# A two-way state-space scan rewritten from a loop over sequences into a rolling program

**Profiler page.** The page is one execution under the profiler, slowest core; times in us unless marked ns, Lnnn a source line. Parts: engine busy times, 40 slices in busy tenths (PEclk is TensorE's granted clock), DMA queues, the critical chain, the costliest instruction groups (busy, mean ns, idle before and its releaser), DMA issues. The chain is left out here.

```text
span 8469.3 us, 123982 instructions
## 1 busy us (share of the span) xinstructions
PE 6094.0 (72%) x46161; PEld 3016.1 (36%) x46352; DVE 4274.2 (50%) x6846; ACT 3054.3 (36%) x6729; POOL 1907.5 (23%) x1689
## 2 busy tenths in 40 slices
PE   5557567876678876665789997777776666677677
PEld 3445251115432222222345443443443333344343
DVE  4324436653357647888544444444445555444444
ACT  1002323553335614433112223553543333354453
POOL 0112042113232104444110001432420000242341
PEclk6558677887778987877868878998997777899898
DMA  1001013211111000000032221111100000110110
GB/s 42 4 32 46 22 55 77 66 53 52 57 54 39 26 14 0 0 0 0 7 60 51 51 50 29 37 30 41 37 23 7 0 0 0 36 38 24 45 39 23
DMA packets 261149, 269.25 MB, mean 32 GB/s; under 512 B 113472, under 2 KB 190657, under 8 KB 258689
## 3 DMA queue, kind: packets, MB, share of 16 engines
q1 hardware_dynamic: 250368, 240.70, 11.0%
q0 software_dynamic: 10240, 21.25, 0.8%
HBM read 123.03 MB, written 71.66 MB: 23 GB/s over the span
## 5 line engine op out<-in xcount | busy, mean ns | idle before, releaser
L2170 PE MATMUL ps<-s_l2b_hc,ident 128*128 128x512 f32 x512 | 362.2, 847 | 331.9 <-DVE s_l2b_hc L2333 331.9
L1942 DVE TENSOR_REDUCE s_l3l_negmax<-ps 128x4 f32<-128x512 f32 x256 | 175.0, 684 | 743.3 <-PE ps L1783 743.3
L2118 POOL TENSOR_TENSOR s_l2b_Bx<-s_l2b_du,s_l2b_B 128x512 f32<-128x512 f32 x256 | 406.6, 1610 | 473.9 <-ACT s_l2b_B L2240 411.0
L1783 PE MATMUL ps<-s_l3l_qk 64*64 64x64 f32 (+1 forms) x5632 | 298.0, 256 | 287.1 <-DMA s_l3l_qk<-s_l3l_rope 267.9
L1873 ACT ACTIVATE s_l3l_probs<-ps,s_l3l_biases,s_l3l_q_inverse 128x128 f32<-128x128 f32 x1024 | 455.6, 462 | 53.0 <-DVE s_l3l_biases L1944 52.6
L2325 DVE TENSOR_TENSOR_SCAN s_l2b_state<-s_l2b_decay,s_l2b_Bx 128x512 f32<-128x512 f32 x256 | 390.0, 1563 | 155.2 <-ACT s_l2b_decay L2246 113.3
L1721 POOL TENSOR_TENSOR s_l3l_probs<-s_l3l_probs,s_l3l_inverse 128x512 f32<-128x512 f32 x256 | 267.1, 1043 | 828.6 <-DVE s_l3l_inverse L1923 828.4
L1745 PE MATMUL ps<-s_l3l_hs,s_l3l_wqk 128*128 128x512 f32 x512 | 304.3, 702 | 177.8 <-DVE s_l3l_prod L1897 95.4
L1057 DVE TENSOR_REDUCE s_L3a_negmax<-ps 128x1 f32<-128x128 f32 (+3 forms) x512 | 236.2, 488 | 345.6 <-PE ps L893 343.1
L638 DVE TENSOR_REDUCE s_L1a_negmax<-ps 128x1 f32<-128x512 f32 x512 | 316.6, 682 | 149.0 <-PE ps L501 148.2
L1035 ACT ACTIVATE s_L3a_pt<-ps 128x256 f32<-128x256 f32 (+3 forms) x512 | 195.3, 434 | 513.3 <-PE ps L893 511.5
(11 more groups left out here) (654 smaller groups left out, 14161.8 us busy)
## 6 DMA issues: line engine op xcount, KB each, us to landing
s_l3l_qk<-s_l3l_rope SPq DMA_DIRECT2D x1024, 64.0 KB
scratch_rope<-s_L3a_rope SPq DMA_DIRECT2D x32, 512.0 KB, 2.8
ks<-scratch_parts SPq DMA_DIRECT2D x384, 32.0 KB
s_L3a_qs<-scratch_rope SPq DMA_DIRECT2D x64, 128.0 KB
ks<-scratch_rope SPq DMA_DIRECT2D x64, 128.0 KB
s_L0e_slots<-scratch_sent SPq DMA_DIRECT2D x16, 396.0 KB, 5.6
s_L1e_slots<-scratch_sent SPq DMA_DIRECT2D x16, 396.0 KB, 5.7
scratch_square<-s_L1a_rows SPq DMA_DIRECT2D x24, 256.0 KB, 3.0
```

Source lines behind the costliest of these rows:

```text
L1783: mm = pe.matmul(out[rows, P * k + at:P * k + at + size], t["qk"][rows, b % 2, c, 64 * m:64 * m + 64], t["qk"][rows, b % 2, 4 + c, key:key ...
L2118: pool.tensor_tensor(t["Bx"][:, n % 2, k, :], t["du"][:, b % 2, k, :], t["B"][:, n % 2, :], ALU.mult).then_inc(s["bx_ready"], 1)
L2170: pe.matmul(ps[:, 4 + k, :], g["ident"][:, :], t["hc"][:, n % 2, k, :], start=(n == 0), stop=(n == STATES - 1)).then_inc(s["summed"], 1)
```

**Starting point.**

| what | value |
|---|---|
| time of three runs, median | 8472.45 us |
| span of the profiled execution | 8469.3 us |
| instructions | 123982 |
| TensorE busy | 6094.0 us (72%) |
| VectorE busy | 4274.2 us (50%) |
| ScalarE busy | 3054.3 us (36%) |
| GpSimd busy | 1907.5 us (23%) |

**Task.**

```python
zxbcdt = u @ W_in.T                       # z 256, xBC 256 + 4*64, dt 2*4
dt = softplus(concat(dt_fwd, dt_bwd[:, ::-1]) + dt_bias)
xBC = silu(conv1d(xBC, conv_w, 7 taps, centred, per channel) + conv_b)
def step(state, ins):                     # forwards, and on the reversed sequence; 4 heads of 64, 64 states
    x_t, dt_t, B_t, C_t = ins
    ex = exp(A[None, :, None, None] * dt_t[:, :, None, None])
    state = state * ex + x_t[..., None] * B_t[:, :, None, :]
    y_t = sum(state * C_t[:, :, None, :], axis=-1)
    return (state, y_t)
# each direction's y is moved on by one token
diag = repeat(einsum('bld,hd->blh', x_og, fc_D_w) + Dp, 64)
y = y_fw + y_bw + x_og * diag
rms = sqrt(mean(y * y) + 1e-5)
y = norm_w * (y / rms) * silu(z)
return einsum('ble,de->bld', y, W_out)
```

**Patch.** The stage is unrolled. Step sizes of all eight sequences are made once, four sequences on the rows of one tile, three copies each; the running sums are split into three bf16 parts (`parts`), so one bf16 product with a 0/1 matrix (`pickb`) spreads a row. The 1e30 masks are gone: GpSimd zeroes the wrong half of the diagonal tiles of `G` (`affine_select`) and the product clamps `E` at 1. Channel tiles 2 and 3 are convolved by seven TensorE products with diagonal weights; tiles 0 and 1 stay on VectorE. A unit is a pair of heads of one direction; four units make a sequence. Its two heads write the lower and upper 64 partitions of one bank, and both directions share that bank, shifted by one column. In unit q of sequence b, side work of b-1 and b+1 runs through two banks (6 and 7). GpSimd applies the gate. The old bodies, shown above, go; the added lines, cut:

```diff
+    WIDE = 10 * P
+    SLOT = [{0: 0, 1: 4 * P, 3: 7 * P, 2: 8 * P}, {3: 0, 2: 4 * P, 0: 7 * P, 1: 8 * P}]
+    GRAMS = [(0, (0,)), (0, (1, 3)), (0, (2,)), (1, (3,)), (1, (2, 0)), (1, (1,))]
+    ROWS3 = 96
...
+    def reach(d, st):
+        return (st * P, T) if d == 0 else (0, (st + 1) * P)
+    def width(d, st):
+        lo, hi = reach(d, st)
+        return hi - lo
+    def entering(b):
+        return [("in", b, k) for k in (2, 3, 0, 1)]
+    def leaving(b, what):
+        return [(what, b, k) for k in range(2)] if what == "fc" else [(what, b)]
+    def side_work(b, q):
+        items, following = [], b + 1 < BATCH
+        if q == 0:
+            items += leaving(b - 1, "fc") if b else []
+            items += entering(b + 1) if following else []
+        if q == 1:
+            items += leaving(b - 1, "mean") if b else []
+            items += [("conv", b + 1, k) for k in (2, 3)] if following else []
+        if q == 2 and following:
+            items += [("z", b + 1, k) for k in range(2)]
+        if q == 3:
+            items += leaving(b - 1, "out") if b else []
+            items += grams(b + 1) if following else []
+        return items
+    def grams(b):
+        return [("gram", b, n) for n in range(len(GRAMS))] + [("turn", b, k) for k in range(2)]
+    FIRST = entering(0) + [("conv", 0, 2), ("conv", 0, 3), ("z", 0, 0), ("z", 0, 1)] + grams(0) + [("cols", 0)]
+    LAST = leaving(BATCH - 1, "fc") + leaving(BATCH - 1, "mean") + leaving(BATCH - 1, "out")
+    def order():
+        yield from FIRST
+        for b in range(BATCH):
+            for q in range(4):
+                yield from side_work(b, q)
+        yield from LAST
+    place = {item: (6 + n % 2, n // 2) for n, item in enumerate(order())}
...
+            def mask(b):
+                for n in range(len(GRAMS)):
+                    taken(pool, ("gram", b, n))
+                for d in range(2):
+                    for st in range(4):
+                        at = SLOT[d][st] + (0 if d == 0 else st * P)
+                        tile = t["G"][:, b % 2, d, at:at + P]
+                        sign = 1 if d == 0 else -1
+                        pool.affine_select(out=tile, in_=tile, compare_op=ALU.is_ge, fill=0.0, base=0, pattern=[[sign, P]], channel_multiplier=-sign).then_inc(s["masked"], 1)
+            def gate(b):
+                pool.wait_ge(s["sq_ready"], START + b + 1)
+                for k in range(2):
+                    taken(pool, ("z", b, k))
+                    pool.tensor_tensor(t["y"][:, k, :], t["y"][:, k, :], t["silu_z"][:, b % 2, k, :], ALU.mult).then_inc(s["gated"], 1)
...
+            def side(item):
+                bank, n = place[item]
+                pe.wait_ge(s[f"taken{bank}"], START + n)
+                what, b = item[:2]
+                out = ps[:, bank, :]
+                tokens = h[:, b * T:(b + 1) * T]
+                xbc = t["xbc"][:, b % 2, :, :]
+                if what == "in":
+                    mm = pe.matmul(out, t["in_w"][:, item[2], :], tokens, start=True, stop=True)
+                elif what == "z":
+                    mm = pe.matmul(out, t["in_w"][:, 4 + item[2], :], tokens, start=True, stop=True)
+                elif what == "conv":
+                    k = item[2]
+                    taken(pe, ("in", b, k))
+                    for tap in range(7):
+                        mm = pe.matmul(out, t["taps"][:, k - 2, tap, :], t["padded"][:, k, tap:tap + T], start=(tap == 0), stop=(tap == 6))
+                elif what == "gram":
+                    d, sts = GRAMS[item[2]]
+                    for k in (2, 3):
+                        taken(pe, ("conv", b, k))
+                    rows, at = slice(64 * d, 64 * d + 64), 0
+                    for st in sts:
+                        lo, hi = reach(d, st)
+                        mm = pe.matmul(out[:, at:at + hi - lo], xbc[rows, 2, st * P:(st + 1) * P], xbc[rows, 3, lo:hi], start=True, stop=True)
+                        at += hi - lo
...
+            def picks(U):
+                b, d, k = unit(U)
+                pe.wait_ge(s["e_ready"], START + max(2 * (U - 1), 0))
+                for odd in range(2):
+                    head = 8 * (b % 4) + 4 * d + 2 * k + odd
+                    pe.matmul(ps[:, 2 * (U % 2) + odd, :], t["pickb"][:, head, :], t["parts"][:, b // 4, :], start=True, stop=True).then_inc(s["picked"], 1)
+            def values(U):
+                b, d, k = unit(U)
+                pe.wait_ge(s["m_ready"], START + 2 * U + 2)
+                if U % 4 == 0:
+                    for half in range(2):
+                        taken(pe, ("turn", b, half))
+                if d == 0:
+                    pe.wait_ge(s["y_made"], START + max(2 * (b - 1) + k + 1, 0))
+                for n, st in enumerate(range(4) if d == 0 else range(3, -1, -1)):
+                    lo, hi = reach(d, st)
+                    at = 1 + SLOT[d][st]
+                    for odd in range(2):
+                        rows = slice(64 * odd, 64 * odd + 64)
+                        if d == 1:
+                            out, moving = ps[rows, 4 + k, 0:hi - 1], t["E"][:, U % 2, odd, at + 1:at + hi]
+                        elif st == 0:
+                            out, moving = ps[rows, 4 + k, 0:T], t["E"][:, U % 2, odd, 0:T]
+                        else:
+                            out, moving = ps[rows, 4 + k, lo + 1:T], t["E"][:, U % 2, odd, at:at + T - lo - 1]
+                        mm = pe.matmul(out, t["xT"][:, b % 2, k, st, rows], moving, start=(d == 0 and n == 0), stop=(d == 1 and n == 3))
+                mm.then_inc(s["pv_done"], 1)
+            for half in range(2):
+                for p in range(4):
+                    mm = pe.matmul(ps[:, half, :], t["dt_w"][:, p, :], h[:, (4 * half + p) * T:(4 * half + p + 1) * T], start=(p == 0), stop=(p == 3))
+                mm.then_inc(s["dt_summed"], 1)
+            for item in FIRST:
+                side(item)
+            pe.wait_ge(s["parts_ready"], START + 1)
+            picks(0)
+            for U in range(UNITS_ALL):
+                if U + 1 < UNITS_ALL:
+                    picks(U + 1)
+                if U:
+                    values(U - 1)
+                for item in side_work(*divmod(U, 4)):
+                    side(item)
+            values(UNITS_ALL - 1)
+            for item in LAST:
+                side(item)
...
+            def take(item):
+                what, b = item[:2]
+                if what not in ("in", "z", "conv", "gram"):
+                    return
+                out = ready(act, item)
+                if what == "in":
+                    k = item[2]
...
+                    taken_by(act.activation(t["padded"][:, k, 3:3 + T], out, ACT.Copy), item)
...
+            def exponentials(U):
+                b, d, k = unit(U)
+                act.wait_ge(s["pv_done"], START + max(U - 1, 0))
+                for odd in range(2):
+                    act.wait_ge(s["picked"], START + 2 * U + odd + 1)
+                    for n, st in enumerate(range(4)):
+                        lo, hi = reach(d, st)
+                        at, tile = 1 + SLOT[d][st], 4 * (b // 4) + st
+                        head = 8 * (b % 4) + 4 * d + 2 * k + odd
+                        bias, sign = (t["ncols"], 1.0) if d == 0 else (t["cols"], -1.0)
+                        ins = act.activation(t["E"][:, U % 2, odd, at:at + hi - lo], ps[:, 2 * (U % 2) + odd, lo:hi], ACT.Exp, bias=bias[:, tile, head:head + 1], scale=sign)
+                    ins.then_inc(s["e_ready"], 1)
...
+            for U in range(UNITS_ALL):
+                b, q = divmod(U, 4)
+                exponentials(U)
+                if q == 0:
+                    for item in side_work(b, 0):
+                        take(item)
+                    if b:
+                        squares(b - 1)
+                if q == 2:
+                    if b:
+                        deviation(b - 1)
+                    if b + 1 < BATCH:
+                        for k in (2, 3):
+                            take(("conv", b + 1, k))
+                        convolved(b + 1)
+                        for item in side_work(b, 2):
+                            take(item)
+                if q == 3:
+                    for item in side_work(b, 3):
+                        take(item)
+            squares(BATCH - 1)
+            deviation(BATCH - 1)
...
+            u, e, log, rows = (t[a][0:ROWS3, :, :] for a in ("u", "e", "log", "rows"))
+            own(vec.tensor_scalar(rows, e, 1.0 / 5, None, ALU.mult))
+            for c in (-1.0 / 4, 1.0 / 3, -1.0 / 2, 1.0):
+                own(vec.scalar_tensor_tensor(out=rows, in0=rows, scalar=c, in1=e, op0=ALU.add, op1=ALU.mult))
...
+            for half in range(2):
+                own(vec.tensor_tensor_scan(t["e"][0:ROWS3, half, :], t["one"][0:ROWS3, :], t["u"][0:ROWS3, half, :], 0.0, ALU.mult, ALU.add))
```

(216 more changed lines are left out.)

148 lines of the change are left out of this document (50 added, 98 removed).

**Effect.** Run time went down by 4.7%.

The changed kernel takes 8074.74 us (median of four runs, 8066.49 to 8078.34) against 8472.85 us: a ratio of 0.9531, 95% interval [0.9518, 0.9545]. That is 398 us less, beyond the forecast of 8185 us and its range of 8110 to 8290. In a later series on another chip the same pair gave 0.9508 [0.9493, 0.9522].

The account below looks back on a forecast made before the run. Order, not an engine, bounded the old scan; afterwards TensorE sets the pace. Eight sequences of 56 us (448), prologue 65 and tail 25 make 538 for 846, some 308 less, 20 held back: 8185 us, range 8110 to 8290.

Parts of the forecast that it names:

- 50 us of TensorE: In each sequence of the changed scan: float32 products of 46 us, with bf16 spreading and transposes about 50.
- 6 of waits: In each sequence: the combine before its first products and six gram copies through two banks make about 50 us into 56.
- 538 us: Whole scan stage after the change: eight sequences 448 us, prologue 65, tail 25, in place of 846.
- 20 held back: Of the 308 us expected gain in the scan stage, 20 us kept back for waits not seen.
- the prologue: Start of the changed scan stage: step sizes for all sequences, at half clock, 65 us.
- the tail: End of the changed scan stage, on top of the eight sequences: 25 us.
- 54 products: Float32 TensorE products of 512 columns in a sequence, 0.86 us each at full clock: 46 us; 20 are values.
- TensorE sets the pace: In a changed sequence TensorE has about 50 us of work, VectorE about 33 and ScalarE 35.
- The rival, low clock all through a sequence: Waits keep the clock at 0.60: 100 us a sequence, stage 890, kernel about 8515 us; chance of slower 0.04.
- 1.7 us for each product: Time of one of a sequence's float32 products if waits keep the clock at 0.60; about 1.7 us.
- 28 convolution steps: VectorE's convolution in the old kernel, at 752 ns a step; a sequence's first 44 us wait for it.

**Why the forecast had the right cause and too small a gain.**

The kernel got 398 us faster because the scan stage shrank from 845.7 to 439.6 us, and two causes are shown by their own runs. The larger is less work and shorter steps in each sequence: with all of the new instructions but every sequence still finished before the next begins, the stage took 571.5 us, 274 less than before. Of these, dropping the mask products, the second spreading and the split of the exponentials took 106 us from the stage of the old kernel; how the other 168 us divide among the step sizes made once, the convolution on TensorE, the paired values and the rest, no run shows. The smaller is rolling: letting neighbours' heads and tails run beside the units took the other 132 us. The forecast had both, and had the direction. Put back alone into the new kernel, single parts cost the stage little: the convolution of two tiles 42 us, the float32 spread 18, the values one half after the other 16.

What failed is the size of a sequence. The forecast counted 50 us of TensorE and 6 of waits, 56 in all; it was 48.6 in the sequence read closely and 49.2 in the mean of five. Of the stage it had 538 us, and 20 held back: 558 against 439.6. Those 118 us are 59 for eight sequences at 56 instead of 48.6, 20 held back for waits that did not come, 20 because from the first spread to the last values it took 369 us, not 8 x 48.6 = 389 (mainly the last sequence, with no successor's head beside it: its values are through in 21 us), 14 in the prologue (51 us from the first product to the first spread, not 65) and 5 in the tail.

In the 59 us the mis-sized term is the values (TensorE's products with the masked exponentials): 20 of the 54 products, 17.2 us a sequence, were charged one after another. Two heads write the lower and the upper 64 partitions, and as neighbours in the queue they run at the same time: four units took 9.2 us. With the same products ordered half by half a unit took 3.86 us and not 2.31. The Trainium skill, TensorEngine Tiling (Array Packing), Key Properties, says that tiles operate independently; the trace agrees, with 1.7 for the "up to 2x" of that page's Theoretical Speedup.

The rest of the 50 us was right: less 8 us for the values it is 42, and with the residual add put early TensorE was busy for 42.4 us in a sequence of 43.6 at clock 1.00 (columns: stretch, length, busy time of TensorE, its weight loads, VectorE, ScalarE and GpSimd, clock):

```profile
6566.60:6610.20 43.60, 42.39 (x151) 18.45 (x152) 32.97 (x34) 28.22 (x54) 5.33 (x10) 1.00 0.00 0
```

The 6 us of waits came out right in size, 48.6 less 42.4 being 6.2, but by luck: the waits that the forecast named, for the combine and for the gram copies, took 0.62 and 0.25 us in that sequence, and most of the rest is the wait for the residual add and the low clock behind it. And work and waits do not simply add. With the values ordered half by half TensorE's work was 6 us a sequence more, and the stage paid only 16.5 us, because the gram products lost most of their wait and, in four of six sequences, the low clock behind it. When the wait was first removed, by an earlier residual add, the same re-ordering cost 35.6 us. In that order TensorE had nearly the forecast's 50 us of work (48.3 us busy at clock 1.00, with the early add), and a sequence took 49.4 us with the early add and 50.9 in the mean with the late one, not 56.

"TensorE sets the pace" was right only in part. In the changed kernel a steady sequence has 2.9 us of idle TensorE, and behind the longest piece (1.88 us, for the residual add that VectorE queued behind products that wait for exponentials) the granted clock fell from 1.00 to 0.62 in the mean of 9 us. Moving that one add took 25 us from the stage. Taking work off TensorE instead, by putting convolution tiles back on VectorE, made the stage longer both times (42 us for two tiles, 30 for one). The rival, low clock all through a sequence, did not come: the steady stretch ran at 0.92 to 0.93, well above the old head's 0.60. The price that the forecast gave it, 1.7 us for each product, was set too high, too: at 0.60 a product of 0.86 us would take 1.43 us. And of the 28 convolution steps that the forecast read at 752 ns, four take 547 ns; its sum does not use them.

**What to carry to other kernels.**

Before adding up an engine's work, look at which neighbours in its queue use different parts of it; here the order of two loops was worth 1.5 us in 3.9. Do not add waits to the work of an engine that is nearly full without asking whether they shrink when the work grows: here 50 us of added products cost 16 us while another wait was left, and 36 when it was gone. In a rolling program the order within each engine's queue is the schedule: one small instruction behind the wrong wait cost 25 us of 440 here.

**What the runs showed of the hardware that I had not expected.**

- Two float32 products with 64 columns of weights, outputs on different halves of the partitions: 2.31 us for a unit in alternate order, 3.86 us half by half, same instructions.
- A gap of 1.88 us was followed by a granted clock of 0.62 in the mean of 9 us (0.50, or 1.2 GHz, for 6 of them) in the sequence read closely, and by slow products in all six steady sequences; 1280 columns took 3.96 to 4.63 us in the four that show them in a row of their own. With the gap removed they took 2.50 or 2.51 us each time. A large gap is not needed for a fall: with one of 0.33 us the same columns were slow in two of six sequences, and with none above 0.2 us the clock still fell to 0.50 for about 3 us behind the grams in every second sequence. What decides it there stays open.
- VectorE's convolution step took 752 ns with the gate on VectorE, and 863 in the mean of a stage in which GpSimd's gate runs beside the first of two tiles; six steps took 6.47 us beside it, 4.69 without. The Trainium skill, GPSIMD Engine Reference, Specifications, says that GpSimd's SBUF interfaces are shared, with contention where VectorE's instruction has two SBUF inputs; this trace agrees. Avoiding it did not pay here: with the gate on VectorE the stage was 20.6 us longer.
